# A fused attention and routing stage: scatters issued one image later, two source buffers for the weight folding, the last rows and the blank rows on VectorE

**Profile.** How to read it: one execution, slowest core, us unless ns; L and a number is a source line. 1 busy time by engine, 2 the same in 40 slices (tenths; PEclk the granted TensorE clock), 3 DMA queues, 4 the chain that set the end, 5 groups by cost and what they waited for, 6 DMA issues and landing times. The chain is left out here.

```text
span 2541.0 us, 41266 instructions
## 1 busy us (share of the span) xinstructions
PE 1978.4 (78%) x13306; PEld 1084.9 (43%) x13307; DVE 1438.4 (57%) x3128; ACT 1095.5 (43%) x1690; POOL 783.3 (31%) x931
## 2 busy tenths in 40 slices
PE   5839799988989898989148886797669884399994
PEld 2413223222323232322136775465445552388883
DVE  4856588877777787841225654662335444344444
ACT  4620176655556565658024442352125332144443
POOL 1241000415142423234625554000002455344442
PEclk9866699999989998989579998799889875699996
DMA  3472522222222232102023333312101131233325
GB/s 134 182 168 83 110 26 43 32 53 40 46 43 46 43 55 40 29 18 67 23 79 87 91 88 111 140 42 59 38 27 42 55 104 49 71 84 82 82 76 209
DMA packets 136877, 184.20 MB, mean 72 GB/s; under 512 B 45152, under 2 KB 88416, under 8 KB 134432
## 3 DMA queue, kind: packets, MB, share of 16 engines
q1 hardware_dynamic: 116512, 135.08, 22.2%
q0 software_dynamic: 20224, 47.26, 5.7%
HBM read 101.14 MB, written 71.12 MB: 68 GB/s over the span
## 5 line engine op out<-in xcount | busy, mean ns | idle before, releaser
L731 DVE TENSOR_REDUCE mx<-bank 128x1 f32<-128x512 f32 x1024 | 638.8, 683 | 208.4 <-PE bank L522 149.3
L687 ACT ACTIVATE P<-bank 128x1024 f32<-128x1024 f32 x512 | 499.3, 1021 | 331.1 <-PE bank L626 269.8
L522 PE MATMUL bank<-ks,qs 96*128 96x512 bf16 x1024 | 364.8, 409 | 100.6 <-DVE mx L731 76.3
L1230 POOL DMA_INDIRECT results<-yo,places x284 | 274.1, 965 | 313.9 <-DVE yo L1220 219.3
L626 PE MATMUL bank<-qs,ks 99*128 99x512 bf16 x1024 | 312.7, 389 | 4.6 <-ACT P L687 3.1
L1146 PE MATMUL bank<-xt,up 128*128 128x256 f32 x1136 | 278.4, 389 | 30.8 <-DVE xt L1197 16.6
L606 PE MATMUL bank<-P,vt 128*32 128x512 f32 x2048 | 281.2, 622 | 1.5 <-ACT P L687 1.5
L2238 POOL DMA_INDIRECT dispatched<-planes,places x128 | 123.6, 965 | 487.7 <-DVE stats L2082 368.2
L522 PEld LDWEIGHTS bank<-ks,qs 96*128 96x128 bf16 x1024 | 102.3, 101 | 326.8 <-DVE mx L731 214.3
L1146 PEld LDWEIGHTS bank<-xt,up 128*128 128x128 f32 x1136 | 207.6, 193 | 62.5 <-issue 27.4
L626 PEld LDWEIGHTS bank<-qs,ks 99*128 99x128 bf16 x1024 | 77.7, 98 | 292.9 <-ACT P L687 178.0
(11 more groups left out here) (294 smaller groups left out, 2613.8 us busy)
## 6 DMA issues: line engine op xcount, KB each, us to landing
xr<-dispatched SPq DMA_DIRECT2D x142, 130.0 KB
y<-results SPq DMA_DIRECT2D x64, 256.0 KB
qk_parts<-parts SPq DMA_DIRECT2D x16, 768.0 KB, 4.9
qs<-qk_parts SPq DMA_DIRECT2D x96, 128.0 KB
ks<-qk_parts SPq DMA_DIRECT2D x96, 128.0 KB
v_turned<-vt SPq DMA_DIRECT2D x8, 1024.0 KB, 3.9
vt<-v_turned SPq DMA_DIRECT2D x8, 1024.0 KB
P<-e_to_fold POOLq DMA_DIRECT2D x8, 643.0 KB
```

The lines of the kernel that those rows point to most:

```text
L522: pe.matmul(bank[:, slot, :], qs[0:KB, par, h, c * C:(c + 1) * C], ks[0:KB, par, h, half * HALF:(half + 1) * HALF], start=True, stop=True) ...
L687: act.activation(P[:, x % SLOTS, :], bank[:, 2 * pair:2 * pair + 2, :] .rearrange("p a t -> p (a t)"), ACT.Exp).then_inc(probs_ready, 1)
L731: dve.tensor_reduce(mx[:, k // 2, k % 2:k % 2 + 1], bank[:, slot, :], AX.X, ALU.max).then_inc(unit_freed, 1)
L1230: pool.indirect_dma_start(yd_dram, bass.IndirectOffsetOnAxis(places[:, p, q:q + 1], 0), yo[:, p, q, :], None).then_inc(sent[p], 16)
```

**Old kernel.**

| what | value |
|---|---|
| time, median of 3 runs (lowest to highest) | 2548.77 us (2545.76 to 2550.17) |
| profiled execution: its time, the span in its trace | 2543.15 us, 2541.0 us |
| busy share of the span: PE, DVE, ACT, POOL | 78%, 57%, 43%, 31% |
| `first` of this stage: TensorE's first and last row maxima begin | 179.09 us, 308.22 us |
| TensorE busy in 200-220, 260-280, 280-300 us; granted clock | 18.87, 11.47, 13.50 of 20 us; 0.64, 0.67, 0.59 |
| DMA share in 160-180 and 260-280 us | 0.87, 1.08 |
| image 7's choice of experts: ranks copied on DVE | 1235.28 us |
| first transfer of the next stage | 1298.30 us |

**Task.**

```python
# first attention, 8 heads of 16 channels, 1024 pixels an image
weight = softmax(einsum('bct,bcs->bts', q, k), axis=-1)
a = einsum('bts,bcs->bct', weight, v).reshape(b, c, t)
x = x + einsum('oc,bct->bot', proj_w, xf + a) + proj_b
# routing: 8192 tokens, 8 experts, the best 2 of each token
t = _ln_t(_to_tokens(x))                       # (t - mean) / sqrt(var + eps)
probs = softmax(t @ router_w + router_b, axis=-1)
topk_p, topk_i = jax.lax.top_k(probs, 2)
# first MoE: nothing lies between w1 and wg, wv, so w1 @ wg and w1 @ wv are folded beforehand
h = einsum('td,edh->teh', xf, w1) + b1
gated = silu(einsum('teh,ehf->tef', h, wg) + bg) * (einsum('teh,ehf->tef', h, wv) + bv)
y = einsum('tef,efd->ted', gated, w2) + b2
```

**Change tried.** It does three things in that stage. The folding gets two source buffers: experts 0 and 1 are loaded ahead of everything else on GpSimd, and the load for expert e+2 is issued when expert e is done. The scatters of image b-2 are issued in body b, behind the last division of image b-1, and no longer at the end of the body before; image 6's stay at the end of the last body. In `last`, VectorE normalizes image 7's rows and fills the blank buffer; GpSimd finds the places before it finishes the rows, and then scatters.

```diff
...
-    source, w1t, product = spare(W1_COLS + WGV_COLS + BIAS_COLS), spare(2 * C), spare(4 * C + 4)
+    sources = [spare(W1_COLS + WGV_COLS + BIAS_COLS) for _ in range(2)]
+    w1t, product = spare(2 * C), spare(4 * C + 4)
...
-                pe.wait_ge(source_loaded, 16 * e + 16)
+                pe.wait_ge(source_loaded[e % 2], 16 * (e // 2) + 16)
                 for k in range(2):
-                    ins = pe.transpose(bank[:, 0, k * C:(k + 1) * C], source[:, k * C:(k + 1) * C], w["ident"])
+                    ins = pe.transpose(bank[:, 0, k * C:(k + 1) * C], sources[e % 2][:, k * C:(k + 1) * C], w["ident"])
...
+            def normalize_last():
+                b = B - 1
+                dve.tensor_tensor(per["ms"][:], mv[:, :, 0], per["rs"][:], ALU.mult).then_inc(normed, 1)
+                dve.wait_ge(normed, 17 * b + 1)
+                for k in (1, 0):
+                    for q in range(G):
+                        if k == 0:
+                            dve.wait_ge(normed, 17 * b + 2 + q)
+                        dve.tensor_scalar(outgoing[:, q, k, 0:C], outgoing[:, q, 0, 0:C], per["rs"][:, q:q + 1], per["ms"][:, q:q + 1],
+                                          ALU.mult, ALU.subtract).then_inc(normed, 1)
+
+            def blank_part(part):
+                if part:
+                    dve.wait_ge(blanks_sent, 16 * part * E // 2)
+                dve.memset(blank, 0.0).then_inc(blank_ready, 1)
+                dve.wait_ge(blank_ready, 2 * part + 1)
+                n = min(E // 2, BLANKS - part * E // 2)
+                ids = w["blank_rows"][:, part * E // 2 * SQ:(part * E // 2 + n) * SQ]
+                dve.tensor_copy(blank[:, 0:n].rearrange("t n (q r) -> t (n q) r", q=SQ)[:, :, ROW - 1:ROW],
+                                ids.unsqueeze(2)).then_inc(blank_ready, 1)
...
                 copy_ranks(B - 1, 3, LAST + 6)
+                normalize_last()
+                blank_part(0)
                 set_places(B - 1)
...
+                for part in range(1, 4):
+                    blank_part(part)
...
+                for e in range(2):
+                    pool.dma_start(sources[e], to_fold[e]).then_inc(source_loaded[e], 16)
                 pool.memset(ks[KB:KM, :, :, :], 1.0).then_inc(ones_set, 1)
                 pool.wait_ge(ones_set, 1)
                 for e in range(E):
-                    if e:
-                        pool.wait_ge(fold_ready, e)
-                    pool.dma_start(source, to_fold[e]).then_inc(source_loaded, 16)
-                    if e:
-                        pool.dma_start(folded[e - 1], product).then_inc(fold_stored, 16)
                     if e == 4:
                         split_rows(0, 0, FIRST_UNITS.index(("rows", 0)) + 1)
                     pool.wait_ge(product_copied, 2 * e + 2)
-                    pool.tensor_tensor(product[:, 4 * C:], product[:, 4 * C:], source[:, W1_COLS + WGV_COLS + 2:], ALU.add).then_inc(fold_ready, 1)
-                pool.wait_ge(fold_ready, E)
-                pool.dma_start(folded[E - 1], product).then_inc(fold_stored, 16)
+                    pool.tensor_tensor(product[:, 4 * C:], product[:, 4 * C:], sources[e % 2][:, W1_COLS + WGV_COLS + 2:], ALU.add).then_inc(fold_ready, 1)
+                    pool.wait_ge(fold_ready, e + 1)
+                    pool.dma_start(folded[e], product).then_inc(fold_stored, 16)
+                    if e + 2 < E:
+                        pool.dma_start(sources[e % 2], to_fold[e + 2]).then_inc(source_loaded[e % 2], 16)
 
             def last():
                 divide(B - 1, 3)
-                normalize(B - 1)
+                locate(B - 1, LAST + 6)
                 finish_rows(B - 1)
-                locate(B - 1, LAST + 6)
                 send(B - 1)
-                pool.wait_ge(unit_filled, LAST + 2)
-                for part in range(4):
-                    pool.wait_ge(blanks_sent, 16 * part * E // 2)
-                    pool.memset(blank, 0.0).then_inc(blank_ready, 1)
-                    pool.wait_ge(blank_ready, 2 * part + 1)
-                    n = min(E // 2, BLANKS - part * E // 2)
-                    ids = w["blank_rows"][:, part * E // 2 * SQ:(part * E // 2 + n) * SQ]
-                    pool.tensor_copy(blank[:, 0:n].rearrange("t n (q r) -> t (n q) r", q=SQ)[:, :, ROW - 1:ROW],
-                                     ids.unsqueeze(2)).then_inc(blank_ready, 1)
                 pool.wait_ge(sent, B * SENDS)
 
             def body(b, before, par, base, prev, more):
@@ -1009,6 +1025,8 @@
                 split_rows(b, 1, base + units.index(("rows", 1)) + 1)
                 if prev:
                     divide(before, 3)
+                    if before:
+                        send(before - 1)
                 divide(b, 0, base + units.index(("proj", 1)) + 1 if prev else None)
                 if prev:
                     normalize(before)
@@ -1019,7 +1037,7 @@
                     finish_rows(before)
                     locate(before, base + units.index(("ranks", 0)) + 1)
                 divide(b, 2)
-                if prev:
+                if not more:
                     send(before)
 
             over_images(pool, first, body, last)
```

More of the change, by code:

```diff
@@ L396, in attend_and_route_first @@
     blank = a[:].rearrange("c g t -> c (g t)")[:, 0:E // 2 * SQ * ROW].rearrange("c (n r) -> c n r", n=E // 2)
-    source_loaded, w1_turned, w1_copied, multiplied = sem("source_loaded"), sem("w1_turned"), sem("w1_copied"), sem("multiplied")
+    source_loaded = [sem("source0_loaded"), sem("source1_loaded")]
+    w1_turned, w1_copied, multiplied = sem("w1_turned"), sem("w1_copied"), sem("multiplied")
     product_copied, bias_summed, fold_ready, fold_stored = sem("product_copied"), sem("bias_summed"), sem("fold_ready"), sem("fold_stored")
@@ L535, in turn_w1, with wgv @@
             def turn_w1(e):
-                pe.wait_ge(source_loaded, 16 * e + 16)
+                pe.wait_ge(source_loaded[e % 2], 16 * (e // 2) + 16)
                 for k in range(2):
-                    ins = pe.transpose(bank[:, 0, k * C:(k + 1) * C], source[:, k * C:(k + 1) * C], w["ident"])
+                    ins = pe.transpose(bank[:, 0, k * C:(k + 1) * C], sources[e % 2][:, k * C:(k + 1) * C], w["ident"])
                 ins.then_inc(w1_turned, 1)
-            def wgv(k, f, end):
-                return source[:, W1_COLS + k * 4 * C + f:W1_COLS + k * 4 * C + end]
+            def wgv(e, k, f, end):
+                return sources[e % 2][:, W1_COLS + k * 4 * C + f:W1_COLS + k * 4 * C + end]
             def multiply(e):
@@ L546, in multiply @@
                 for k in range(2):
-                    ins = pe.matmul(bank[:, 1, :], w1t[:, k * C:(k + 1) * C], wgv(k, 0, 4 * C), start=(k == 0), stop=(k == 1))
+                    ins = pe.matmul(bank[:, 1, :], w1t[:, k * C:(k + 1) * C], wgv(e, k, 0, 4 * C), start=(k == 0), stop=(k == 1))
                 ins.then_inc(multiplied, 1)
@@ L553, in sum_bias @@
                     for k in range(2):
-                        ins = pe.matmul(bank[:, 2, f:f + 1], wgv(k, f * C, (f + 1) * C), source[:, at + k:at + k + 1],
+                        ins = pe.matmul(bank[:, 2, f:f + 1], wgv(e, k, f * C, (f + 1) * C), sources[e % 2][:, at + k:at + k + 1],
                                         start=(k == 0), stop=(k == 1))
```

**Predicted.** The prediction took the chip to be limited by something else in each of three places, the tail bounding the program directly. Sum: 2548.8 - 27 (tail) - 16 (folding) - 0 (images) = 2506 us, 2480 to 2532 us in 8 of 10 cases.

**Outcome.** New time over old: 0.9753, so faster.

The changed kernel takes 2493.96 us (median of 10 runs, 2475.34 to 2505.06) against 2555.94 us for the kernel before in 10 runs (2545.76 to 2570.10; the first three of these gave the 2548.77 us above). The ratio is 0.9753, 95% interval 0.9721 to 0.9785: faster by about 62 us. The profiled execution took 2501.32 us.

A forecast was written before the change was run, and what follows sets the result against it.

The forecast's parts named there:

- The tail: End of the stage: VectorE normalizes in about 4 us, scatters start earlier, blanks run beside them; 27 us less.
- the expected disturbance: End of the stage: blanks and scatters running together may disturb each other, making the gain fewer than 27 us; no size given.
- The folding: Source loads one expert ahead remove two later waits, about 13 us, and part of the first, 10.2 us; 16 us counted.
- The images: Between folding and the stage's end: as many scatters stay, so the engines' stops move with them; 0 us.
- The way to the other side: Moved scatters meet next image's bulk loads, stops double or triple, six images lose 10 us each: 2566 us; slower 0.06.

**Why the prediction was right, and where it was not.**

The prediction was 2506 us, from 27 us less in the tail, 16 us less in the folding and nothing in the images between. Measured: 2493.96 us, a ratio of 0.9753 (0.9721 to 0.9785). All three parts gained about the same: by the traces 25.7 us in the tail, 24.2 us in the images and 20.6 us in the folding. So the time fell for three reasons of like size: an overlapped tail, earlier source loads, and scatters whose stop now falls on a time in which TensorE has other work. Two of the three steps were right. That the total came out within 12 us of 2506 is partly luck: a reduction of 43 us was forecast and about 62 us were measured, and the ten-run time before (2555.94 us) lies 7 us above the three-run time (2548.77 us) that the sum started from.

**The tail: right.** The step was that VectorE normalizes the last image's rows in about 4 us instead of GpSimd's 12.58, that the scatters therefore start some 7 us sooner, and that the blank rows run beside them and not behind them. The sixteen normalizations took 4.81 us; the prediction's own two rows, 0.23 us for 64 columns and 0.42 us for 256, would have given an estimate of 4.7 us for 128 columns. The first scatter came 7.5 us after the ranks were copied instead of 13.6, and from the last scatter's issue to the next stage it was 6.8 us instead of 27.4 (1220.93 to 1227.76 against 1270.88 to 1298.30). With the tail alone changed, ranks copied to next stage took 36.9 us against 62.8, and the kernel's ratio was 0.9875 (0.9799 to 0.9952). By the trace some 6 us of the gain come from the earlier first scatter and 20.6 us from the blanks' overlap, of which 1 us is lost again: the expected disturbance is small, the scatters' issue takes 23.0 us from first to last, 22.0 before.

**The folding: right mechanism, one term too small.** The step was that loading one expert ahead removes the two later waits for sources, about 13 us, and saves only part of the first, 10.2 us, because the early loads compete with the query and key loads. TensorE's waits for sources fell from 23.5 to 0.5 us. The wait for keys grew from 16.0 to 20.1 us; it is 15.4 to 16.1 us in the three kernels with one buffer and 19.8 to 22.5 us in the three with two, so the competition is there, at about 4 us. The first transposition still began 6.8 us sooner (186.29 against 193.09 us), where 3 had been counted; the rest of the folding gave 13.8 us. With the two buffers alone image 0 began 20.2 us earlier and the stage that follows kept its length. The ratio of that kernel, 0.9965 (0.9925 to 1.0005), does not confirm the 20 us at the end of the program: its interval ends just short of them. That they last is read from the trace only up to the next stage.

**The images: wrong.** The step was: as many scatters stay, so the stops that come with them move along and cost the same, 0 us. The stops did move along and stayed about as long: ScalarE's longest gap in each of the six sets was 6.9 to 9.6 us before and 5.4 to 8.9 us after. What they cost changed. At the end of a body TensorE had only work that needs answers of ScalarE and VectorE at each step, so it stood too, and a set of 16 scatters (those of one image) lengthened the image by 10.8 to 13.5 us. Early in the next body the set meets the projection of the image before, whose matrix products need nobody's answer until they are done, and costs 7.7 to 8.6 us. Six sets were moved; 24.2 us were gained. With the scatters moved alone the images took 20.4 us less and the kernel's ratio was 0.9892 (0.9813 to 0.9971). And with the changed kernel's projection put behind the stop a set cost 14.2 us (43.5 us between two divisions of GpSimd that are 29.3 us apart without scatters), and the kernel took 2522.60 us instead of 2493.96: the gain hangs on the projection lying inside the stop.

**What the projection inside the stop is worth has two parts.** Moving it out costs 6.4 us a set (14.2 - 7.8). One part is the work itself: the projection takes 5.3 us at full clock (663.52 to 668.83 us where it lies behind the stop), and inside the stop it fills time in which TensorE would stand. The other is TensorE's clock behind the stop, which neither the prediction nor the experiments reckoned with. In images 1 to 5 of the four kernels with the projection outside the stop (20 sets), the clock granted in the 6 us after it was 0.50 to 0.59, and a set cost 10.7 to 14.5 us. In the two kernels with the projection inside (10 sets), six sets had a clock of 1.00 there and cost 7.7 to 8.0 us, two had 0.72 and 0.73 and cost 9.2 and 8.6 us, and two had 0.50 and 0.51 and cost 10.2 and 10.3 us. So some 2.5 us of a set's price go with the clock. This is read by comparing sets; no run changed the clock alone.

**The way to the other side did not happen.** It was that the scatters would meet the next image's bulk loads and each stop would double or triple. They do meet them now: in image 2's set the share of the DMA engines is 1.04 to 1.08 from 616 to 628 us, where it was 0.15 during a set before. But the stops are no longer than before.

**The sum.** The three kernels with one part each give 0.35%, 0.9 to 1.1% and 1.0 to 1.25%, 2.3 to 2.7% together, and the whole change 2.5%: the parts add up within their intervals. In the profiled pair the span fell by 41.5 us only, though the next stage began 70.5 us sooner. The 29 us between are in code that the change does not touch: from the next stage's first transfer to the end it took 1242.7 us before and 1271.7 after, and 1246.3 to 1259.6 us in the four other kernels, among them one that has all of the change. The profiled execution of the kernel before was 12.8 us faster than that kernel's median, and the one after 7.4 us slower than its own, so 20 of the 29 us come from which executions were profiled. One profile of each kernel is not enough there; the repeated runs are what counts.

**What to carry to other kernels.**

A stall that comes with an operation moves when the operation moves, but its price is set by what the bounding engine can do in the meantime: put such an operation where that engine has work that needs no answer, and look at the clock it is granted behind the stall, too. Overlapping work that runs behind the last critical operation of a stage, like filling and storing blanks, was worth more here (20.6 us) than moving the arithmetic ahead of it to a faster engine (some 6 us). When a term is set to zero because "as much of it stays", ask whether its neighbours stay too.

**What the runs showed of the hardware that was not expected.**

**A set of 16 scatters stops the engines, and the trace doesn't say why.** In the two sets looked at closely, one before and one after, VectorE first starts late, after 2.54 and 2.58 us of idleness, 10 us after the first scatter (at 747.90 after 737.94, and at 629.91 after 619.84 us), and ScalarE's long gap ends 1 to 3 us after the last one has been issued (759.22 after 758.00; 642.64 after 639.86). That is not so in every set: in image 1's before, it ends at 518.02 us, and the last scatter starts at 518.63. By the profile TensorE's last products before the stop ended at 754.23 us (753.60 + 0.63), and VectorE, which by the program waits for them, went on at 759.85. The Trainium skill's page "Perfetto Trace Analysis", section "Summary: the profiler window per engine type", says that for TensorE the profile's end is an estimate and that the time in which a semaphore's update spreads is not shown at all. By that rule the trace can't tell late products from late semaphores in this gap of 5.6 us, in which neither engine has an instruction. What in the scatters causes it stays open; it was not tried.

**Scatters behind a busy VectorE.** In the tail of the changed kernel GpSimd waited 4.26 us between the first and the second scatter (0.30 between the others), while VectorE went through its plan and a fill with one pause of 0.28 us (1196.84 to 1203.69 us). It waited 4.33 us with the tail alone changed, and 3.17 us in the kernel before, where the plan ran too. The Trainium skill's page "SBUF — State Buffer", section "Who interferes with whom", says that VectorE's operations in a two-port mode lock GpSimd out of a shared port, so that it can't write descriptors. The trace agrees only in time and place: 3.0 of the 4.26 us pass under TENSOR_TENSOR and TENSOR_REDUCE (1198.65 to 1201.74 us), which that section counts as having no two-port mode. No run here took the plan away, so the cause is not shown.

**The clock in the first expert stage.** Windows of the kernel before and after over the first 260 us of that stage (last but two: the granted clock):

```profile
1298.30:1558.30 260.00, 220.02 (x1224) 182.17 (x1225) 147.12 (x406) 108.78 (x207) 126.72 (x132) 0.97 0.33 88
```

```profile
1227.76:1487.76 260.00, 209.23 (x1108) 177.11 (x1109) 131.67 (x367) 98.12 (x188) 114.92 (x120) 0.91 0.30 81
```

The same code ran at 0.97 of the full 2.4 GHz in one profile and at 0.91 in the other, and got through 1224 products of TensorE in one and 1108 in the other. From the first to the last scatter of its results the stage took 258.7 us before and 283.1 us after, 24.4 of the 29 us above. Whether the lower clock is their cause or follows from waits in that stage is open.
